# A vision-transformer tower on one core: five float32 projections computed as three products of rounded parts, with a part of the middle steps one position later

## The chip, the core and the metric

The kernel runs on one core of one Trainium2 chip. The metric is the device time of one execution in microseconds (us); lower is better. Five engines of the core work side by side, each through its own instructions in order, and wait for each other through semaphores: TensorE (PE: matmuls and transposes; PEld is its weight load), VectorE (DVE), ScalarE (ACT), GpSimd (POOL) and SyncE (SP), which here issues nearly all DMAs.

## The reference

Sixteen gray edge images of 256 rows by 256 columns are made from the input, a class row is put ahead of each, and two layers follow:

```python
h = tok(x, scharr)                                   # gray, two 3x3 convolutions, abs, sum / 2
h = concatenate([cls_tok, h], axis=1)                # 16 x 257 x 256
h = h + attn(layernorm(h), W_qkv, W_out)             # layer 1: 16 heads of 16, causal window of 128
h = h + ffn_block(layernorm(h), ln1_w, ln2_w, wqkv, wo, gate_w, w13, w2)   # layer 2

# layer 1:   qkv = x @ W_qkv; softmax(mask(q k^T / 4)) v; @ W_out
# layer 2:   h = rmsnorm(x) * ln1_w; qkv = h @ wqkv^T; rope(q), rope(k)
#            x = x + attention(q, k, v) @ wo^T       # 16 query heads, 4 key heads, causal
#            h = rmsnorm(x) * ln2_w; top 2 of 8 experts by softmax(h @ gate_w^T)
#            out = x + sum over the 2 experts of w2(silu(w1 h) * w3 h) * weight
```

Everything is float32. The projections this text is about are those of layer 1's queries (q1), keys (k1), values (v1) and output (out1), and layer 2's qkv (qkv2).

## The kernel before

The work has two parts. In the first, all images go through the edge image, both attentions and the choice of experts; in the second, 72 tiles of 128 tokens go through the experts. The second part is not touched.

In the first part an attention of one image is a *run* of eight head pairs (p = 0 to 7). A run writes its pairs' steps in a fixed order: `s` (scores of rows, for the maxima), `st` (scores transposed, for the exponentials), `pv` (times the values), `mt` (maxima turned). Each pair has two places, 2p and 2p+1, at which steps of *other* images stand: place 2p comes after the pair's `s`, `pv` and `mt` and before its `st`, place 2p+1 behind its `st`. So `st2` stands between places 4 and 5, and the scores `s` of pair 3 and then place 6 follow. The tables `FRONT`, `MIDDLE`, `BACK`, `EDGES` and `IMAGE` (lines 274 to 279) name these steps by place. In the steady state two runs alternate: one carries BACK (end of layer 2 of an earlier image), FRONT (layer 1's norm and projections) and IMAGE (gray parts); the other carries MIDDLE (layer 1's output to layer 2's rope) and EDGES (convolutions `conv0`, `conv1` and their sum and statistics, `sum1`). One pair of such runs is one image. Each engine is given the steps in this one order, with only its own share of each.

A projection goes like this. TensorE turns the normed rows (`tr_y1`, `tr_o1`, `tr_y2`, line 1028) into a PSUM bank, ScalarE copies the bank into `yT` (line 825, 128x512), and TensorE multiplies by the weights: `project_T` for q1 and k1 (line 1036), `project` for v1 and out1 (line 1046), `project_qkv2` (line 1136). These are plain float32 matmuls, and the profile counts two instructions for each. The scores (lines 1065, 1072, 1124, 1126) and convolutions (line 1014) already work on operands rounded to fp32r, with a high and a low part where accuracy wants it; such a matmul is one instruction.

The two projection outputs that matter for VectorE: out1 is read by `sum2` (line 1548 and statistics, then POOL's power at line 686), `norm2` and `hn` (line 1574) make the rows that `tr_y2` turns; `rope` (VectorE 1586 to 1590, POOL 716 to 720) follows qkv2, and `qk2` turns its result (line 1150). In the other run `sum3` (lines 1601 to 1609) reads layer 2's output projection out2, which stands at place 4 beside `tr_y1`. `s` has a VectorE share of two maxima (lines 1478 to 1483) and, every second pair, the negated maxima (1488, 1493). VectorE works through all this strictly in the written order.

Two banks, 6 and 7, serve all steps other than the attention's own in turn; the next user of a bank waits until the reader of the last has counted it read.

## Time and profile before

| | |
|---|---|
| timed runs | 1534.1, 1538.56, 1541.37 us; median 1538.56 |
| profiled execution | 1530.15 us, span of its trace 1528.2 us |
| mean granted TensorE clock | 0.955 of 2.4 GHz |
| busy: PE, PEld, DVE, ACT, POOL | 1319.9, 1064.5, 887.1, 556.5, 388.2 us |
| first part, steady state | 212 to 974 us of the span, 13 images |
| experts | from about 1100 us |

The span is the time from the first to the last instruction of the trace; the profiled execution's own time is 1.95 us longer. A matmul's start is recorded when the engine takes it up, and ends are modelled, so the spacing of a row of matmuls is read from the starts, not from the mean duration.

### The profile page before, as it was taken

The page shows a single profiled execution, that of the slowest core. Times are in us where ns is not written, and L with a number is a line of the kernel's source. Part 1 is how long each engine was busy: PE and PEld are TensorE (multiplying, and loading weights), DVE is VectorE, ACT ScalarE, POOL GpSimd, SP SyncE. Part 2 cuts the span into 40 slices and gives each one's busy share as a digit, 9 for nine tenths or more (in the row PEclk, how much of TensorE's full clock was granted, in tenths as well). Part 3 has the DMA queues.
Part 4 walks back from the last instruction along what each step waited for, and adds up shares of the span by engine and source line. Part 5 has one row for each costly group of instructions (what it writes and reads, how often), then busy time and mean ns, then how long its engine had stood idle before and what let it go on. Part 6 is the DMA issues. An engine that isn't in the chain of part 4 may idle for free.

```text
span 1528.2 us, 28948 instructions
## 1 busy us (share of the span) xinstructions
PE 1319.9 (86%) x9511; PEld 1064.5 (70%) x9512; DVE 887.1 (58%) x3141; ACT 556.5 (36%) x1001; POOL 388.2 (25%) x541
## 2 busy tenths in 40 slices
PE   0577799999999999999999998867279999999994
PEld 0465677778777777777778777655168888888883
DVE  4346577777777776776777776735823333333331
ACT  1133244444444444444444444434422222222221
POOL 6002022123123122122122122122423333333332
PEclk9799899999999999999999999977589999999997
DMA  3331524524534534444344344226333332222324
GB/s 125 84 99 43 153 68 127 157 73 121 156 86 122 143 99 122 119 118 126 104 129 130 90 112 120 62 68 215 127 100 52 50 51 49 49 49 49 49 49 131
DMA packets 74007, 151.92 MB, mean 99 GB/s; under 512 B 12315, under 2 KB 51916, under 8 KB 70252
## 3 DMA queue, kind: packets, MB, share of 16 engines
q1 hardware_dynamic: 60222, 131.77, 30.0%
q0 software_dynamic: 13680, 18.77, 7.1%
q8 instruction: 64, 1.05, 0.3%
q14 instruction: 41, 0.34, 0.1%
HBM read 96.99 MB, written 55.33 MB: 100 GB/s over the span
## 4 chain that ended last, share of the span: by engine, by line
PE 65%; DVE 9%; DMA 9%; SPq 5%; ACT 5%; issue 4%; POOL 2%; POOLq 0%; DVEq 0%; ACTq 0%
PE unit L1243 6%; PE bank L1243 6%; PE unit L1123 5%; DMA qst<-shift 4%; PE bank L1099 4%; PE bank L1046 4%; PE bank L1014 4%; PE bank L1036 4%; ACT prob L843 4%; PE unit L1258 4%; PE bank L1258 3%; PE unit L1124 3%; PE bank L1136 3%; DMA qd<-qhl 3%; SPq L551 3%
## 5 line engine op out<-in xcount | busy, mean ns | idle before, releaser
L843 ACT ACTIVATE prob<-unit 128x768 f32<-128x768 f32 x256 | 207.8, 812 | 203.0 <-PE unit L1126 196.1
L1124 PE MATMUL unit<-qst,kst 128*128 128x256 f32 x512 | 201.4, 422 | 0.0
L1123 PE MATMUL unit<-mask_t,identb 128*128 128x384 bf16 x512 | 172.9, 338 | 26.4 <-DMA qst<-shift 21.8
L1483 DVE TENSOR_REDUCE mx<-unit 128x2 f32<-128x512 f32 (+1 forms) x256 | 175.5, 685 | 3.5 <-PE unit L1072 2.5
L1072 PE MATMUL unit<-kst,qst 128*128 128x256 f32 (+1 forms) x512 | 159.6, 370 | 0.0
L1071 PE MATMUL unit<-mask_s,identb 128*128 128x256 bf16 (+1 forms) x512 | 138.7, 289 | 4.2 <-DVE mx L1483 3.7
L1478 DVE COPY scls<-bank 128x2 f32<-128x2 f32 x256 | 39.9, 156 | 149.9 <-PE bank L1065 148.1
L446 POOL TENSOR_TENSOR idle<-small 128x1 f32<-128x1 f32 x159 | 30.0, 189 | 376.7 <-DMA acc<-yo,orow 169.1
L1099 PE MATMUL bank<-prob,v 128*17 128x256 f32 (+1 forms) x2048 | 110.7, 335 | 13.0 <-ACT prob L843 6.3
L776 POOL DMA_INDIRECT acc<-yo,orow x72 | 112.6, 1564 | 12.1 <-issue 2.8
L1126 PE MATMUL unit<-qst,kst 128*128 128x128 f32 x512 | 115.1, 225 | 0.0
L1065 PE MATMUL bank<-kst,qst 128*128 128x130 f32 x512 | 110.0, 297 | 0.0
L1124 PEld LDWEIGHTS unit<-qst,kst 128*128 128x128 f32 x512 | 102.6, 200 | 7.1 <-issue 3.4
L1479 DVE TENSOR_REDUCE mx<-bank 128x2 f32<-128x260 f32 x256 | 107.1, 418 | 0.0
L1072 PEld LDWEIGHTS unit<-kst,qst 128*128 128x128 f32 x512 | 105.7, 206 | 0.0
L1243 PE MATMUL unit<-w13h,xT 128*128 x288 | 100.0, 408 | 1.0 <-DVE xT L1734 1.0
L1243 PE MATMUL bank<-w13h,xT 128*128 x288 | 99.2, 405 | 0.5 <-issue 0.2
L1126 PEld LDWEIGHTS unit<-qst,kst 128*128 128x128 f32 x512 | 99.2, 194 | 0.0
L1739 DVE TENSOR_TENSOR sg<-sg,unit 128x512 f32<-128x512 f32 x36 | 24.8, 688 | 119.7 <-ACT sg L927 119.7
L1739 DVE TENSOR_TENSOR sg<-sg,bank 128x512 f32<-128x512 f32 x36 | 24.8, 688 | 119.6 <-ACT sg L927 119.6
L825 ACT ACTIVATE shift<-bank 8x256 f32<-8x256 f32 x128 | 47.0, 367 | 124.6 <-PE bank L1082 124.6
L1099 PEld LDWEIGHTS bank<-prob,v 128*17 128x17 f32 x2048 | 47.5, 97 | 60.9 <-ACT prob L843 25.8
(271 smaller groups left out, 2984.8 us busy)
## 6 DMA issues: line engine op xcount, KB each, us to landing
qst<-qd SPq DMA_DIRECT2D x124, 256.0 KB
qd<-qhl SPq DMA_DIRECT2D x32, 512.0 KB, 2.9
kst<-kd SPq DMA_DIRECT2D x60, 258.0 KB, 5.5
xin<-in_x SPq DMA_DIRECT2D x32, 384.0 KB, 6.6
xt<-hs SPq DMA_DIRECT2D x72, 132.0 KB, 2.1
kd<-khl SPq DMA_DIRECT2D x16, 516.0 KB, 3.9
w13l<-in_w SPq DMA_DIRECT2D x8, 1024.0 KB, 8.4
kst<-kd SPq DMA_DIRECT2D x64, 64.5 KB, 2.9
```

Source lines behind the costliest of these rows:

```text
L776: pool.indirect_dma_start(out=acc, in_=yo[n][:], in_offset=None, compute_op=ALU.add, out_offset=bass.IndirectOffsetOnAxis(ap=orow[n][:, 0: ...
L843: act.activation(prob[p % 4][:], unit[1][:, :, 0:TC], ACT.Exp).then_inc(sem("exp"), 1)
L1065: ins = pe.matmul(near[:, u * QC:(u + 1) * QC], qst[held][:, n, 0:P], kst[held][:, key_place(n, a), 0:QC], start=False, stop=(u == 1))
L1071: pe.matmul(bank[u][:, skip:KC], identb[:], mask_s[:, a, QC + skip:SC], start=True, stop=False)
L1072: ins = pe.matmul(bank[u][:, skip:KC], qst[held][:, n, P:2 * P], kst[held][:, key_place(n, a), skip:KC], start=False, stop=True)
L1099: ins = pe.matmul(bank[5][32 * j:32 * j + HD + 1, c + t * P:c + 2 * P], z.v[a][:, t, h // rep], w[:, t * 2 * P:2 * P + t * P], start=(t == ...
L1123: pe.matmul(o[:, 0:TC], identb[:], mask_t[:, a], start=True, stop=False)
L1124: pe.matmul(o[:, 0:2 * P], kst[held][:, key_place(n, a), 2:P + 2], qst[held][:, n], start=False, stop=False)
L1126: ins = pe.matmul(o[:, 2 * P:TC], kst[held][:, key_place(n, a), P + 2:KC], qst[held][:, n, P:2 * P], start=False, stop=True)
L1243: ins = pe.matmul(bank[2 + 2 * n + half][:], xT[n][:, part, k * P:(k + 1) * P], w[:, bass.ds(e, 1), k, half * FFN:(half + 1) * FFN], start ...
L1479: dve.tensor_reduce(z.mx[:, 0, heads], near, AX.X, ALU.max).then_inc(sem("max"), 1)
L1483: dve.tensor_reduce(z.mx[:, 1, heads], far[:, :, skip:KC], AX.X, ALU.max).then_inc(sem("max"), 1)
```

## The change

Each of the five projections' weights is held as two tensors, the weight rounded to fp32r (`h`) and the rest (`l`). The turned rows are held in two parts as well: ScalarE writes `yT_high`, and a new VectorE step (`ly1`, `lo1`, `ly2`: `rows_low`) writes `yT_low` = rows minus `yT_high`. Each product w·y is then w_h·y_h + w_l·y_h + w_h·y_l, three fp32r matmuls in place of one float32 matmul. TensorE's wait for the rows is now for VectorE's step, which also frees the bank. `yT_high` and `yT_low` are single buffers shared by all images; out2 and the gate's logits keep float32 with a third, shared buffer `yT`. In MIDDLE, out1 and sum2, norm2, hn, tr_y2 and qkv2 stand one place later; rope stays at 13 and qk2 at 15.

At the start the weights are split: ScalarE rounds them (`w_low`, and with `cls_scale` the others), VectorE makes the rests (`w_low`, `cls_low`); VectorE's earlier copies that reordered the columns of `w_qkv1` (lines 1313, 1314) are gone, since ScalarE writes in the new order. Both weights of qkv arrive by two DMAs each, 18 constants in all. The class row's products use both parts of these weights in float32, so twice as many matmuls. The class row's residual has no buffer of its own any more and is stored early by SP (`class_saved`); GAP only moves where the experts' buffers lie.

```diff
         edgew = sb(A, "edgew", [70, 2, P], F32R)
         lnw = sb(A, "lnw", [P, 2, KT])
-        w_qkv1 = sb(A, "w_qkv1", [P, KT, 3 * D])
-        w_out1 = sb(A, "w_out1", [P, KT, D])
-        w_qkv2 = sb(A, "w_qkv2", [P, KT, 384])
+        w_qkv1 = [sb(A, f"w_qkv1{c}", [P, KT, 3 * D], F32R) for c in "hl"]
+        w_out1 = [sb(A, f"w_out1{c}", [P, KT, D], F32R) for c in "hl"]
+        w_qkv2 = [sb(A, f"w_qkv2{c}", [P, KT, 384], F32R) for c in "hl"]
+        yT_high = sb(A, "yT_high", [P, KT, 2 * P], F32R)
+        yT_low = sb(A, "yT_low", [P, KT, 2 * P], F32R)
         w_out2 = sb(A, "w_out2", [P, KT, D])
...
+        yT = sb(A, "yT", [P, KT, 2 * P])
         late(slots[1])
...
         EDGES = {7: ["conv0", "conv1"], 9: ["sum1"]}
-        FRONT = {4: ["norm1", "tr_y1"], 6: ["q1", "lq1", "k1"], 9: ["lk1"], 15: ["v1"]}
-        MIDDLE = {2: ["o1", "n1"], 4: ["tr_o1"], 5: ["out1", "sum2"], 6: ["norm2"], 7: ["hn"], 8: ["tr_y2"],
-                  10: ["qkv2"], 13: ["rope"], 15: ["qk2", "low2"]}
+        FRONT = {4: ["norm1", "tr_y1"], 5: ["ly1"], 6: ["q1", "lq1", "k1"], 9: ["lk1"], 15: ["v1"]}
+        MIDDLE = {2: ["o1", "n1"], 4: ["tr_o1"], 5: ["lo1"], 6: ["out1", "sum2"], 7: ["norm2"], 8: ["hn"], 9: ["tr_y2"],
+                  10: ["ly2"], 11: ["qkv2"], 13: ["rope"], 15: ["qk2", "low2"]}
...
             return mixed
-        FIRST = ([(1, 0, x) for x in ("gray", "gray_h", "gray_l", "cls_norm", "conv0", "cls_turn", "conv1", "cls_qkv", "sum1", "norm1",
-                                      "cls_keys", "tr_y1", "q1", "lq1", "k1", "lk1", "queries0", "keys0", "v1", "cls_scale")]
+        FIRST = ([(1, 0, x) for x in ("gray", "gray_h", "gray_l", "cls_norm", "conv0", "cls_turn", "w_low", "conv1", "cls_qkv", "sum1", "norm1",
+                                      "cls_keys", "tr_y1", "ly1", "q1", "lq1", "k1", "lk1", "queries0", "keys0", "v1", "cls_scale", "cls_low")]
...
                               .rearrange("p o (f y x) -> p (o f) y x", f=2, y=3)),
-                             (small[:], c_small), (ident[:], c_ident), (w_qkv1[:], wqkv1),
+                             (small[:], c_small), (ident[:], c_ident), *((raw_qkv1[k], wqkv1[:, k]) for k in range(KT)),
...
+            def first_weights_rounded(i, s):
+                for k in range(KT):
+                    act.activation(w_qkv1[0][:, k, 0:4 * P].rearrange("p (m d h) -> p m d h", m=4, d=HD),
+                                   raw_qkv1[k][:, 0:4 * P].rearrange("p (m h d) -> p m d h", m=4, d=HD), ACT.Copy)
+                    ins = act.activation(w_qkv1[0][:, k, 4 * P:], raw_qkv1[k][:, 4 * P:], ACT.Copy)
+                ins.then_inc(sem("w_high"), 1)
+
+            def other_weights_rounded(i, s):
+                for k in range(KT):
+                    act.activation(w_qkv2[0][:, k], raw_qkv2[k], ACT.Copy, scale=lnw[:, 0, k:k + 1])
+                act.activation(w_out1[0][:], raw_out1[:], ACT.Copy).then_inc(sem("w_high"), 1)
+
...
+            def rows_high(i, s, g):
+
+                act.wait_ge(*written(i, s, g))
+                act.activation(yT_high[:], full(i, s, g), ACT.Copy).then_inc(sem(f"{g}_high"), 1)
...
+                pe.wait_ge(sem("w_qkv1"), 1)
                 cmm("qkv", "trc",
-                    [(fc[:, 0:D], [(fk[k], w_qkv1[:, k, 2 * D:3 * D]) for k in range(KT)])]
-                    + [(fd[:, m * P:(m + 1) * P], [(w_qkv1[:, k, D + m * P:D + (m + 1) * P], fk[k]) for k in range(KT)])
+                    [(fc[:, 0:D], [(fk[k], w[:, k, 2 * D:3 * D].bitcast(F32)) for w in w_qkv1 for k in range(KT)])]
+                    + [(fd[:, m * P:(m + 1) * P], [(w[:, k, D + m * P:D + (m + 1) * P].bitcast(F32), fk[k])
+                                                   for w in w_qkv1 for k in range(KT)])
...
+            def levels(w, s):
+
+                return (w[0], yT_high), (w[1], yT_high), (w[0], yT_low)
+
             def project_T(i, s, g, w, c0):
                 g_free(pe, i, s, g)
                 for m in range(2):
                     for k in range(KT):
-                        ins = pe.matmul(gbank(i, s, g)[:, m * 2 * P:(m + 1) * 2 * P],
-                                        w[:, k, c0 + m * P:c0 + (m + 1) * P], slots[s].yT[:, k],
-                                        start=(k == 0), stop=(k == KT - 1))
+                        for n, (part, rows) in enumerate(levels(w, s)):
+                            ins = pe.matmul(gbank(i, s, g)[:, m * 2 * P:(m + 1) * 2 * P],
+                                            part[:, k, c0 + m * P:c0 + (m + 1) * P], rows[:, k],
+                                            start=(k == 0 and n == 0), stop=(k == KT - 1 and n == 2))
                 ins.then_inc(sem("g_written"), 1)
...
-            queries_keys = ra[:].rearrange("p n c -> p (n c)")[:, 0:4 * P]
-            for k in range(KT):
-                link(dve.tensor_copy(queries_keys, w_qkv1[:, k, 0:4 * P]))
-                link(dve.tensor_copy(w_qkv1[:, k, 0:4 * P].rearrange("p (m d h) -> p m d h", m=4, d=HD),
-                                     queries_keys.rearrange("p (m h d) -> p m d h", m=4, d=HD)))
-
...
+            def first_weights_low(i, s):
+                dve.wait_ge(sem("w_high"), 1)
+                for k in range(KT):
...
+                                           ALU.subtract))
+                    link(dve.tensor_tensor(w_qkv1[1][:, k, 4 * P:], raw_qkv1[k][:, 4 * P:], w_qkv1[0][:, k, 4 * P:].bitcast(F32),
+                                           ALU.subtract))
...
+            def other_weights_low(i, s):
+                dve.wait_ge(sem("w_high"), 2)
+                for k in range(KT):
+                    link(dve.scalar_tensor_tensor(out=w_qkv2[1][:, k], in0=raw_qkv2[k], scalar=lnw[:, 0, k:k + 1],
+                                                  in1=w_qkv2[0][:, k].bitcast(F32), op0=ALU.mult, op1=ALU.subtract))
+                link(dve.tensor_tensor(w_out1[1][:], raw_out1[:], w_out1[0][:].bitcast(F32), ALU.subtract))
+                dve.memset(idle[:, 2:3], 0.0).then_inc(sem("scaled_w"), 1)
...
+            def rows_low(i, s, g):
+                dve.wait_ge(sem(f"{g}_high"), i * 2 + s + 1)
+                dve.tensor_tensor(yT_low[:], full(i, s, g), yT_high[:].bitcast(F32), ALU.subtract).then_inc(read_sem(i, s, g), 1)
```

In the order below the names are tensors, and the line numbers of the changed kernel differ: L1028 is L1060 there, L1061 to L1072 are L1108 to L1119, L1123 to L1126 are L1170 to L1173, L1136 is L1184, L1574 is L1639, L1525 is L1586, L1478 to L1493 are L1539 to L1554.

TensorE, the run with MIDDLE, from the turned maxima (`nm`) at pair 4 to qkv2, before and after:

```order
L1082 MATMUL bank<-ident,nm 8x128 x2
L1028 MATMUL bank<-ident,row 128x128 x4
L1123 MATMUL unit<-mask_t,identb 128x384
L1124 MATMUL unit<-qst,kst 128x256
L1126 MATMUL unit<-qst,kst 128x128
...
L1061 MATMUL bank<-mask_s,identb 128x260
L1065 MATMUL bank<-kst,qst 128x130 x2
...
L1072 MATMUL unit<-kst,qst 128x256
L1136 MATMUL bank<-w_qkv,yT 128x384 x4
L1123 MATMUL unit<-mask_t,identb 128x384
L1124 MATMUL unit<-qst,kst 128x256
```

```order
L1129 MATMUL bank<-ident,nm 8x128 x2
L1170 MATMUL unit<-mask_t,identb 128x384
...
L1060 MATMUL bank<-ident,row 128x128 x4
L1108 MATMUL bank<-mask_s,identb 128x260
...
L1170 MATMUL unit<-mask_t,identb 128x384
L1171 MATMUL unit<-qst,kst 128x256
...
L1184 MATMUL bank<-w_qkv2h,yT_high 128x384
L1184 MATMUL bank<-w_qkv2l,yT_high 128x384
L1184 MATMUL bank<-w_qkv2h,yT_low 128x384
```

The transposes of the rows stand behind the pair's transposed scores, and qkv2 behind those of the next pair; qkv2's eight instructions (x4 matmuls here) have become twelve.

VectorE, the same run, from norm2's last row to pair 6, before and after (`row` is hn, `hf` begins sum1, the rows left out are its statistics):

```order
L1574 TENSOR_SCALAR row<-y,rr 128x256 x2
L1478 COPY scls<-bank 128x2
L1479 TENSOR_REDUCE mx<-bank 128x2
L1483 TENSOR_REDUCE mx<-unit 128x2
L1525 TENSOR_TENSOR hf<-hf,tmpf 128x512
...
L1478 COPY scls<-bank 128x2
L1479 TENSOR_REDUCE mx<-bank 128x2
L1483 TENSOR_REDUCE mx<-unit 128x2
L1488 TENSOR_SCALAR nm<-mx 128x2x4
L1493 SCALAR_TENSOR_TENSOR nm<-mx,nm 128x2x4
```

```order
L1544 TENSOR_REDUCE mx<-unit 128x2
L1639 TENSOR_SCALAR row<-y,rr 128x256 x2
L1586 TENSOR_TENSOR hf<-hf,tmpf 128x512
...
L1539 COPY scls<-bank 128x2
L1540 TENSOR_REDUCE mx<-bank 128x2
L1544 TENSOR_REDUCE mx<-unit 128x2
L1549 TENSOR_SCALAR nm<-mx 128x2x4
L1554 SCALAR_TENSOR_TENSOR nm<-mx,nm 128x2x4
L1600 TENSOR_TENSOR yT_low<-bank,yT_high 128x512
L1539 COPY scls<-bank 128x2
```

hn has moved behind the maxima of pair 4's scores, so that it now precedes sum1 directly, and `yT_low` stands behind sum1 and the maxima of the next scores.

VectorE, the other run, around place 5 (`va` and `res` are the end of sum3), before and after:

```order
L1606 SCALAR_TENSOR_TENSOR va<-vb,st 128x2
L1609 TENSOR_TENSOR res<-y,h 128x512
L1478 COPY scls<-bank 128x2
L1479 TENSOR_REDUCE mx<-bank 128x2
L1483 TENSOR_REDUCE mx<-unit 128x2
```

```order
L1671 SCALAR_TENSOR_TENSOR va<-vb,st 128x2
L1676 TENSOR_TENSOR res<-y,h 128x512
L1600 TENSOR_TENSOR yT_low<-bank,yT_high 128x512
L1539 COPY scls<-bank 128x2
L1540 TENSOR_REDUCE mx<-bank 128x2
L1544 TENSOR_REDUCE mx<-unit 128x2
```

The new row stands behind the whole of sum3 and ahead of the next maxima.

## Rows read from the trace of the kernel before

**Rows 1.** The page: each engine's busy time, share of the span, instructions.
```profile
PE 1319.9 (86%) x9511; PEld 1064.5 (70%) x9512; DVE 887.1 (58%) x3141; ACT 556.5 (36%) x1001; POOL 388.2 (25%) x541
```
**Rows 2.** Busy time by stretch; columns: stretch, us, PE, PEld, DVE, ACT, POOL, clock, DMA.
```profile
212.00:974.00 762.00, 718.44 (x6163) 585.16 (x6161) 561.80 (x2031) 342.08 (x610) 165.63 (x233) 1.00 0.42 117
```
**Rows 3.** What PE waited for in 212 to 974: total us, times, longest.
```profile
PE unit L1123 <- DMA qst<-shift: 15.2, 14, 1.5
PE bank L1046 <- ACT yT L825: 9.6, 14, 0.7
```
**Rows 4.** Timeline of PE, run with MIDDLE: start, duration, instruction.
```profile
418.00 0.33 PE L1123 MATMUL unit<-mask_t,identb 128*128 128x384 bf16 x1
...
418.85 2.00 PE L1046 MATMUL bank<-w_out,yT 128*128 128x256 f32 x8
420.68 0.27 PE L1061 MATMUL bank<-mask_s,identb 128*128 128x260 bf16 x1
...
421.46 0.34 PE L1123 MATMUL unit<-mask_t,identb 128*128 128x384 bf16 x1
...
430.72 2.75 PE L1136 MATMUL bank<-w_qkv,yT 128*128 128x384 f32 x8
433.30 0.33 PE L1123 MATMUL unit<-mask_t,identb 128*128 128x384 bf16 x1
...
434.00 0.28 PE L1061 MATMUL bank<-mask_s,identb 128*128 128x260 bf16 x1
```
**Rows 5.** Timeline of DVE, the same run.
```profile
426.18 0.62 DVE L1574 TENSOR_SCALAR row<-y,rr 128x256 f32<-128x256 f32 x2 [0.86 <-POOL rr L686]
427.42 0.16 DVE L1478 COPY scls<-bank 128x2 f32<-128x2 f32 x1 [0.62 <-PE bank L1065]
...
428.51 0.68 DVE L1525 TENSOR_TENSOR hf<-hf,tmpf 128x512 f32<-128x512 f32 x1
...
431.85 0.17 DVE L1493 SCALAR_TENSOR_TENSOR nm<-mx,nm 128x8 fp32r<-128x8 f32 x1
```
**Rows 6.** Timeline of ACT, the same run: the copy of out1's rows.
```profile
418.20 0.60 ACT L825 ACTIVATE yT<-bank 128x512 f32<-128x512 f32 x1
```
**Rows 7.** Lines of DVE by shape in 212 to 974: a low part of 516 columns.
```profile
L1449 DVE TENSOR_TENSOR gray_l<-gray_raw,gray_h 128x516 fp32r<-128x516 f32 x12 | 8.2, 686 | 0.0
```
**Rows 8.** The chain that ended last, same run: start, us, what.
```profile
424.73 2.12 PE bank L1014 x9
...
427.20 0.17 PE bank L1065 x2
...
427.50 0.12 PE unit L1072
```
**Rows 9.** Timeline of PE, run with FRONT.
```profile
394.06 3.62 PE L1036 MATMUL bank<-yT,w_qkv 128*128 128x256 f32 x16
397.51 0.33 PE L1123 MATMUL unit<-mask_t,identb 128*128 128x384 bf16 x1
```
**Rows 10.** Timeline of DVE, run with FRONT: the ends of sum3.
```profile
391.33 0.69 DVE L1601 TENSOR_TENSOR y<-y,bank 128x512 f32<-128x512 f32 x1 [0.25 <-PE bank L1046]
...
393.40 0.69 DVE L1609 TENSOR_TENSOR res<-y,h 128x512 f32<-128x512 f32 x1
```
**Rows 11.** Timeline of all engines at the start.
```profile
2.59 0.43 SPq L502 DMA_DIRECT2D w_qkv<-in_wqkv  x1
...
29.34 0.42 DVE L1313 COPY ra<-w_qkv 128x512 f32<-128x512 f32 x1
...
31.50 0.15 DVE L1320 COPY rr<-small 128x1 f32<-128x1 f32 x1
...
44.50 1.05 PE L956 MATMUL unit<-yT,w_qkv 128*128 128x128 f32 x8
44.53 0.69 DVE L1525 TENSOR_TENSOR hf<-hf,tmpf 128x512 f32<-128x512 f32 x1 [7.30 <-ACT tmpf L816]
...
48.20 0.63 PE L1028 MATMUL bank<-ident,yf 128*128 128x128 f32 x4 [2.65 <-DVE yf L1533]
```

More of the change, by code:

```diff
@@ L280, in vit_tower @@
         IMAGE = {4: ["gray", "gray_h"], 7: ["gray_l"]}
-        LAST_MIDDLE = {0: ["o1"], 1: ["n1", "tr_o1"], 2: ["out1"], 3: ["sum2"], 4: ["norm2"], 5: ["hn"], 6: ["tr_y2"], 7: ["qkv2"],
+        LAST_MIDDLE = {0: ["o1"], 1: ["n1", "tr_o1"], 2: ["lo1", "out1"], 3: ["sum2"], 4: ["norm2"], 5: ["hn"], 6: ["tr_y2"], 7: ["ly2", "qkv2"],
                        8: ["rope"], 10: ["qk2", "low2"], 11: ["queries_end", "keys_end"]}
@@ L901, in _ @@
                                                   gbank(i, s, g)[:, 0:2 * P].rearrange("p (k q) -> p k q", k=2))
-            for g in ("tr_y1", "tr_o1", "tr_y2", "tr_o2", "tr_x"):
-                share[g] = lambda i, s, g=g: take(i, s, g, slots[s].yT[:], full(i, s, g))
+            for g in ("tr_y1", "tr_o1", "tr_y2"):
+                share[g] = lambda i, s, g=g: rows_high(i, s, g)
+            for g in ("tr_o2", "tr_x"):
+                share[g] = lambda i, s, g=g: take(i, s, g, yT[:], full(i, s, g))
             for a in range(2):
@@ L1135, in project_qkv2 @@
                     for k in range(KT):
-                        ins = pe.matmul(gbank(i, s, g)[:, 0:384], slots[s].yT[:, k, t * P:(t + 1) * P], w_qkv2[:, k],
-                                        start=(k == 0), stop=(k == KT - 1))
+                        for n, (part, rows) in enumerate(levels(w_qkv2, s)):
+                            ins = pe.matmul(gbank(i, s, g)[:, 0:384], rows[:, k, t * P:(t + 1) * P], part[:, k],
+                                            start=(k == 0 and n == 0), stop=(k == KT - 1 and n == 2))
                     ins.then_inc(sem("g_written"), 1)
@@ L1169, in project_out @@
                 pe.wait_ge(*read(i, s, f"tr_o{a + 1}"))
-                project(i, s, f"out{a + 1}", (w_out1, w_out2)[a], 0)
+                if a == 0:
+                    project(i, s, "out1", w_out1, 0)
+                else:
+                    project_whole(i, s, "out2", w_out2)
             def logits(i, s):
```

72 lines of the change are left out of this document (47 added, 25 removed).

## The prediction

> **What bounds the kernel now.** I read the page first. TensorE is busy 86% of the span, the next engine 58% [rows 1]; but both are means over parts with different limits, so I asked for the stretches. In the steady state of the first part TensorE is busy 718.4 of 762 us, at a granted clock of 1.00, which is 2.4 GHz [rows 2]. That stretch holds 13 images, 58.6 us each; about 3.4 us of each are idle. VectorE is busy 561.8 of the same 762 us, so it is no bound by its sum, but it is three quarters full and works in written order, so a new step of it can be late where the steps ahead of it are dense. The list of TensorE's waits is short: for the DMA that brings the maxima's rows (15.2 us) and for ScalarE's copy ahead of a product (9.6 us, of out2 for the most part) are the largest [rows 3]. So columns saved on TensorE are time saved only as long as what TensorE waits for does not come later, and the question is what VectorE's new step does at three places of each image. For that I laid the timelines of both engines beside each other in one image and moved them as the new order does.
>
> **The price of a product.** A float32 matmul of 256 columns is two instructions; the 16 of q1 and k1 take 394.06 to 397.51, 3.45 us or 0.216 each [rows 9]. v1 and out1 have eight each, 1.73 us by that; out1 is seen at 418.85 to 420.68, 1.83. qkv2's eight of 384 columns take 430.72 to 433.30, 2.58 [rows 4]. An image pays 9.6 us. The change issues 48 rounded matmuls of 256 columns and 12 of 384. No row shows a chain of exactly that. The nearest from one side is L1072, 256 columns with rounded weights, 0.12 us on the chain; from the other L1014, nine of 512 columns in 2.12, 0.236 each [rows 8]; less 256 columns at 2.4 GHz (0.107) that is 0.129. I take 0.125, and for 384 columns 0.178 (0.12 and 0.236, each moved by 128 columns). The sum is 48 x 0.125 + 12 x 0.178 = 8.1 us, a saving of 1.45 us for an image. Below it can't be cheaper than its columns, 0.107 and 0.160: 7.1 us. Above, the two of 130 columns at L1065 take 0.17, 0.085 each, 0.031 over their columns of 0.054 [rows 8]; with that on top, 0.138 and 0.191, it is 8.9 us.
>
> The rows say that three rounded products are cheaper than one float32 product, by a sixth rather than by a quarter. The Trainium skill, "TensorE: Matmul & The Clock Gate", sections on the back-to-back gap and on LDWEIGHTS, gives columns / 2.4 GHz + 2.5 ns for a matmul and columns / 1.2 GHz for a weight load, 107 ns for 128, that runs beside it, and says that fast weight load is not for float32. By that a matmul of 256 columns would just cover its load at 0.109, and an image would pay 7.2 us; my total below would be 12 us less. The trace has such chains only at other widths, and they are dearer than this rule makes them.
>
> **out1, one place later.** The rows' copy ends at 418.80 [rows 6] and out1 starts at 418.85 [rows 4]: a handover of 0.05. VectorE's low part is a subtraction of 512 columns, 0.69 by L1449 [rows 7]. It would run 418.85 to 419.54 and release TensorE at 419.59. TensorE meanwhile has pair 2's transposed scores (0.70, as 433.30 to 434.00) and now also pair 3's scores (0.78, as 420.68 to 421.46) [rows 4], from 418.00 to 419.48. The move hides the new step but for 0.1 us. Twelve matmuls end at 421.09, where before the same work ended at 421.46: 0.37 us gained.
>
> **qkv2, one place later.** Here the order on VectorE decides. hn used to run at 426.18, before pair 4's maxima, in time that VectorE had free. Now it stands behind these maxima; then sum1, the next maxima and their negation, and only then `yT_low`. Before, that row runs without a hole from 427.42 to 432.02 (431.85 + 0.17), 4.60 us [rows 5]. With hn (0.62) and the low part (0.69) in it, and small gaps, it is 5.9 us. Its start hangs on TensorE's scores and so moves by the 0.37: 427.05 to 432.95, and qkv2 may start at 433.00. TensorE would be there at 430.72 - 0.37 + 0.70 (pair 5's transposed scores, now ahead of it) = 431.05. It waits 1.95 us. Twelve matmuls of 0.178 end at 435.14; before, the same work was done at 434.00 [rows 4]. The run loses 1.1 us. ScalarE's part doesn't decide: its copy has one exponential ahead of it and VectorE is later still. norm2 now waits for POOL's power directly behind sum2, but hn is held by the maxima anyway. rope keeps its place, its results come about 1 us later, as TensorE does, so qk2 gets no new wait; I count nothing there, and nothing for the queues of SP and POOL, whose chains all start from steps that shift together.
>
> **q1, same place.** `ly1` stands behind sum3, which waits for out2 and runs from 391.33 to 394.09 [rows 10]. The low part then takes until 394.81 and q1 starts at 394.86, where it started at 394.06 [rows 9]: 0.8 us of waiting. q1 and k1 take 24 x 0.125 = 3.0 for 3.45, so the place loses 0.35. v1, at place 15, has its operands long since and gains 0.23. The DMA wait ahead of this place is not shortened; its chain starts in the run before.
>
> **The sum.** An image loses 1.1 + 0.35 - 0.23, about 1.2 us: 1.45 saved in matmuls, 2.8 added in waits, 0.1 of handovers lost. For 13 images that is 16 us. At the edges: the two copies L1313 and L1314 and their repeats go, 29.34 to 31.50 [rows 11], 2.2 us; two more constants cost two issues of 0.43, 0.9; the weights' rounding and rests stand ahead of sum1 on VectorE, which moves it from 44.53 by about 2 us (four subtractions, 2.2 us by the rows' rates, behind ScalarE's); the class row's product, 43.6 to 45.5 with the low clock's rate, is doubled and stands between that and the transposes at 48.20, another 0.6, and `ly1` with the class's copies 1.3: with q1 and k1 shorter, 1.5 us net. In the first and last runs TensorE waits for each of five such steps, and each pays 0.75 for the low part less 0.25 to 0.45: 2 us. The last MIDDLE in the loop has no sum1, and gives about 1 back. Together 3 us. The total is +18 or +19 us. On the profiled execution, 1530.15, that is 1549; the median of the runs lies 8.4 us above that execution, and 1538.56 + 18 gives **1556 us**, 1.1% slower. By the bounds of a product alone the change is between 13 x 0.2 + 3 = +5 us and 13 x 2.0 + 3 = +29 us: 1544 to 1568.
>
> **The rivals.**
> - *The waits are hidden and the matmuls' saving stays.* This takes VectorE being ahead of where I put it by 2 us at qkv2. For it: VectorE is busy only 74% of the stretch, and out1's step is hidden indeed. Against it: at that place its row has no hole between 427.42 and 432.02. 13 x -1.45 + 3 = -16: 1522 us. It decides from the point where `yT_low` ends before 431.05 in this image. Chance 0.12.
> - *Half of the waiting is taken up elsewhere*, by holes that TensorE has anyway (the DMA wait of 15.2 us, ScalarE's 9.6 [rows 3]). For it: 3.4 us of an image are idle today. Against it: those waits hang on chains that start at TensorE's own steps. 13 x (1.2 - 1.4) + 3, about 0: 1539 us. Chance 0.14.
> - *The weight loads don't hide behind 256 columns*, or the compiler makes more than one instruction of a rounded product, so that the change doesn't do what it says: at 0.214 and 0.267 each, 13.5 us for an image, +5.4 on top of mine, 70 us more: 1626 us. Against it is the 0.12 of L1072. Chance 0.04.
> - *My case*: 0.70.
>
> **Numbers.** A measurement of this kernel can tell about 0.5% (8 us) from no change. Within my case the lower bound of a product reaches a little into that; I give it 0.05. Slower by over 0.5%: 0.65 + 0.04, rounded to 0.7; within: 0.14 + 0.05, with a share for noise 0.18; faster: 0.12. The range that holds 8 in 10 reaches below my bound (1544) into the second rival, 1535, and above to 1570, and leaves out the first and the third.
>
> **What would show it.** In the changed kernel's trace: TensorE waiting at qkv2 for DVE `yT_low` 13 times for about 2 us; at q1 for the same for about 0.8; at out1 hardly. The starts of q1's twelve 0.12 to 0.13 apart. TensorE's busy time in the steady state about 19 us less, its stretch 16 us longer. VectorE about 33 us busier (48 low parts of 0.69). If the wait at qkv2 is under 0.7 us, my reading of VectorE's row is wrong, and if the waits are there while the time is not longer, then TensorE was not the bound that the windows say.

## The result, and where the time went

The changed kernel takes 1556.3 us (median), the kernel before 1539.6 in the same group of runs. The ratio is 1.012 with a 95% interval of 1.009 to 1.016; a second group, run for the experiments, gave 1.011 (1.007 to 1.014). So it is slower by 1.1 to 1.2%, some 17 us, where 1556 us and +18 were forecast.

The page of the changed kernel, its span and the busy time, share and instructions of each engine, answers [rows 1]:

```profile
span 1554.3 us, 29690 instructions
PE 1313.0 (84%) x9851; PEld 1083.2 (70%) x9852; DVE 927.8 (60%) x3191; ACT 561.7 (36%) x1008; POOL 388.2 (25%) x541
```

TensorE (PE) has 340 matmuls more and is busy 6.9 us less; VectorE (DVE) is busy 40.7 us more. The kernel got longer while its busiest engine got less busy: the time went into waiting. These are TensorE's waits in the changed kernel's thirteen images of the loop, from one qkv2 of the loop to the one thirteen images later (total us, times, longest); the list of before, [rows 3], has the first and the third of them, and neither of the two with `yT_low`:

```profile
PE unit L1170 <- DMA qst<-shift: 19.7, 16, 3.2
PE bank L1184 <- DVE yT_low L1600: 19.6, 13, 1.5
PE bank L1093 <- ACT yT L845: 8.9, 13, 0.7
PE bank L1129 <- DVE khl L1527: 8.8, 13, 0.7
PE bank L1073 <- DVE yT_low L1600: 2.8, 6, 0.8
```

L1184 is qkv2: thirteen waits of 1.5 us for VectorE's low part. L1073 is q1: six waits, 2.8 us together. L1084, out1, isn't in the list: there is no wait. The same stretch by busy time, first the changed kernel and then the kernel before (stretch, us, PE, PEld, DVE, ACT, POOL, clock, DMA):

```profile
209.45:985.07 775.62, 705.24 (x6415) 593.58 (x6415) 593.75 (x2069) 342.67 (x608) 165.70 (x233) 0.99 0.41 114
```
```profile
196.20:956.23 760.03, 717.16 (x6157) 584.20 (x6156) 561.44 (x2031) 341.18 (x609) 166.58 (x235) 1.00 0.42 117
```

From trace to trace the span grew by 26.1 us (1528.2 to 1554.3), and the starts of qkv2 divide it: +13.2 up to the second qkv2 (196.2 to 209.4), +15.6 in the thirteen images of the loop, +1.7 in the image behind them, and -4.4 from its qkv2 to the end. A second trace of the changed kernel has +12.8, +10.4, +3.0 and -3.1. The trace of before lies 9 us under its median, the first trace of the changed kernel at its own, so some 9 of the 26 us belong to that one execution of before; which stretch they are in can't be told from one trace.

In the loop an image went from 58.6 us (median of thirteen) to 59.2, only 0.6 more. The rest of the loop's growth is four long images in the first trace (59.80, 60.20, 61.00 and 63.45) and three in the second (59.50, 60.00, 60.09).

**qkv2 in one image.** TensorE in the changed kernel: start, duration, instruction; in brackets the idle time ahead and what ended it.

```profile
445.58 0.22 PE L1173 MATMUL unit<-qst,kst 128*128 128x128 f32 x1
447.31 0.44 PE L1184 MATMUL bank<-w_qkv2h,yT_high 128*128 128x384 f32 x1 [1.51 <-DVE yT_low L1600]
447.58 0.34 PE L1184 MATMUL bank<-w_qkv2l,yT_high 128*128 128x384 f32 x1
```

And VectorE ahead of it, from pair 4's maxima on:

```profile
441.63 0.16 DVE L1539 COPY scls<-bank 128x2 f32<-128x2 f32 x1 [1.88 <-PE bank L1112]
...
442.72 0.61 DVE L1639 TENSOR_SCALAR row<-y,rr 128x256 f32<-128x256 f32 x2
443.25 0.68 DVE L1586 TENSOR_TENSOR hf<-hf,tmpf 128x512 f32<-128x512 f32 x1
...
445.17 0.15 DVE L1539 COPY scls<-bank 128x2 f32<-128x2 f32 x1
...
446.57 0.68 DVE L1600 TENSOR_TENSOR yT_low<-bank,yT_high 128x512 fp32r<-128x512 f32 x1
```

The row is the predicted one, without a hole: maxima, hn (442.72), sum1 (443.25), the next maxima (445.17), the low part. It takes 5.6 us (441.63 to 447.25) and qkv2 starts 0.06 later. The idle time at qkv2 understates what the wait costs: the last matmul before it would have been followed after 0.06 us, so the loss from start to start is 447.31 - 445.64 = 1.7 us, and the first of qkv2's matmuls then takes 0.27 instead of 0.17. An idle time on TensorE is counted from the modelled end of a matmul whose tail the next one would have overlapped.

### The profile page after: what moved, and what is told of

The parts are those of the page before. It is cut to its first block, busy times and chain, and to the rows that moved or that the text cites. A ratio compares the mean times of both kernels' runs of the same rounds, so it can differ in the third digit from the quotient of the medians.

```text
span 1554.3 us, 29690 instructions
## 1 busy us (share of the span) xinstructions
PE 1313.0 (84%) x9851; PEld 1083.2 (70%) x9852; DVE 927.8 (60%) x3191; ACT 561.7 (36%) x1008; POOL 388.2 (25%) x541
## 4 chain that ended last, share of the span: by engine, by line
PE 60%; DVE 16%; DMA 7%; issue 5%; ACT 5%; SPq 4%; POOL 2%; POOLq 0%; DVEq 0%; ACTq 0%
PE unit L1294 6%; PE bank L1294 6%; PE unit L1170 4%; PE bank L1046 4%; PE bank L1146 4%; PE unit L1309 3%; DMA qst<-shift 3%; PE bank L1073 3%; PE bank L1309 3%; PE bank L1084 3%; ACT prob L863 3%; PE unit L1171 2%; PE bank L1184 2%; DVE mx L1544 2%; PE unit L1118 2%
## 5 line engine op out<-in xcount | busy, mean ns | idle before, releaser
L1170 PE MATMUL unit<-mask_t,identb 128*128 128x384 bf16 x512 | 173.5, 339 | 29.5 <-DMA qst<-shift 25.4
L1119 PE MATMUL unit<-kst,qst 128*128 128x256 f32 (+1 forms) x512 | 161.6, 374 | 0.0
L1539 DVE COPY scls<-bank 128x2 f32<-128x2 f32 x256 | 39.4, 154 | 170.4 <-PE bank L1112 170.3
L1173 PE MATMUL unit<-qst,kst 128*128 128x128 f32 x512 | 114.9, 224 | 0.0
L1119 PEld LDWEIGHTS unit<-kst,qst 128*128 128x128 f32 x512 | 107.3, 209 | 0.0
L1173 PEld LDWEIGHTS unit<-qst,kst 128*128 128x128 f32 x512 | 99.3, 194 | 0.0
L1108 PE MATMUL bank<-mask_s,identb 128*128 128x260 bf16 x256 | 74.5, 291 | 16.5 <-DMA kst<-kd 13.1
```

What stands on the lines that cost most here:

```text
L1119: ins = pe.matmul(bank[u][:, skip:KC], qst[held][:, n, P:2 * P], kst[held][:, key_place(n, a), skip:KC], start=False, stop=True)
L1170: pe.matmul(o[:, 0:TC], identb[:], mask_t[:, a], start=True, stop=False)
L1173: ins = pe.matmul(o[:, 2 * P:TC], kst[held][:, key_place(n, a), P + 2:KC], qst[held][:, n, P:2 * P], start=False, stop=True)
```

## The experiments

All times are ratios to the kernel before, run on the same chip beside them. "The period" is the median time of an image in the loop, from qkv2 to qkv2.

**The low parts taken away.**

```diff
-                return (w[0], yT_high), (w[1], yT_high), (w[0], yT_low)
+                return (w[0], yT_high), (w[1], yT_high), (w[0], yT_high)
-                act.activation(yT_high[:], full(i, s, g), ACT.Copy).then_inc(sem(f"{g}_high"), 1)
+                act.activation(yT_high[:], full(i, s, g), ACT.Copy).then_inc(read_sem(i, s, g), 1)
-                     "ly1": ..., "lo1": ..., "ly2": ...
```

> The changed kernel without the low part of the rows: the third product of each projection reads the rows' high part again, so that TensorE has the same number of matmuls, and VectorE has no subtraction for the rows (48 of 0.69 us less); what it leaves out is the rows' rest in the five projections. Theory A (matmuls save 1.7 us of an image, waits for the low part cost 2.3): no wait at qkv2 and q1 in the loop, a period of about 57.2 us instead of 59.3, and at the edges 4 to 6 us less; the time 1556 - 27 - 5 = 1524. Theory B (half or more of what the matmuls save is lost in the granted clock or in the waits for the DMA): 1535 or more, with a sum of waits for the DMA above 25 us in the 13 images.

Measured: 0.983 (0.980 to 0.987), 1510.7 us; period 56.8. In the loop no wait for a low part is left, and the wait for the DMA is 14.0 us. This splits the change. The low parts cost 1.011 - 0.983, 2.8% or 42 us, more than twice the whole loss; in the traces it is 33 to 38 us of the loop and 10.5 to 10.9 up to the second qkv2 (198.6 against 209.0 and 209.4). Without them the rounded products win. The forecast of 1524 was too high: the start lost 10 us to the low parts, where 4 to 6 were expected for the edges, and the loop 33 to 38, where 27 were expected. The first wait in its list for the loop:

```profile
PE unit L1170 <- DMA qst<-shift: 14.0, 15, 1.4
```

**The move alone.** The kernel before, with float32 products, and only the order of the change:

```diff
-        MIDDLE = {..., 5: ["out1", "sum2"], 6: ["norm2"], 7: ["hn"], 8: ["tr_y2"], 10: ["qkv2"], ...
+        MIDDLE = {..., 6: ["out1", "sum2"], 7: ["norm2"], 8: ["hn"], 9: ["tr_y2"], 11: ["qkv2"], ...
```

> The kernel before with only the move: out1, norm2, hn, layer 2's transposes and qkv2 one place later, all products in float32. Theory A: VectorE's row at qkv2 has hn in it but no low part and qkv2 doesn't need the maxima, only the copied transposes; no new wait of TensorE, the time within 3 us of the kernel before, 1539. Theory B (the move itself costs, as rope and what follows come later): 5 to 10 us slower, with more waiting at the products of probabilities or at the turned scores that stand behind rope.

Measured: 0.9945 (0.992 to 0.997), period 58.2. Neither theory: the move is a gain of its own, 0.5%. In the trace it is 0.25 us of an image on average and 0.4 at the median; the prediction had 0.37 for out1's place. Against this kernel, the one without low parts is 1.1% or 17 us faster, and in the loop 756.7 - 737.6 = 19.1 us, 1.47 us of an image: that is about what the cheaper matmuls bring to the time.

**The low part of layer 2 ahead of the maxima.**

```diff
-                  10: ["ly2"], 11: ["qkv2"], ...
+                  11: ["qkv2"], ...
+        LOW2 = {9: ["ly2"]}
-  ... (1, 1, MIDDLE), (2, 1, EDGES), ...
+  ... (1, 1, MIDDLE), (2, 1, EDGES), (1, 1, LOW2), ...
```

> The changed kernel with layer 2's low part (ly2) one place earlier on VectorE: right behind sum1 and ahead of pair 5's maxima and their negation, which stood before it (0.41 + 0.68 + 0.17 + 0.17 us). Theory A (the row of VectorE ahead of the low part sets when qkv2 may start): the 1.5 us that TensorE waits at qkv2 shrink to 0.2 to 0.4 in each of the 13 images in the loop, and the time falls by 14 to 17 us, to about 1541. Theory B (the image's period is set by the chain of maxima and their DMA, and the wait at qkv2 only shows slack): the wait at qkv2 falls too, but the wait for the DMA of the shift rows grows by nearly as much, from 1.2 us of an image to 2 or more, since pair 5's maxima are 0.7 us later; the time falls by less than 4 us.

Measured: 1.001 (0.999 to 1.003), 1537.5 us; period 57.9. One step of 0.7 us, moved ahead of four that take 1.4, gives back 1.0%, 15 to 17 us. Its waits in the loop:

```profile
PE unit L1171 <- DMA qst<-shift: 16.3, 15, 2.8
...
PE bank L1074 <- DVE yT_low L1601: 4.7, 10, 0.7
PE bank L1185 <- DVE yT_low L1601: 2.3, 13, 0.2
```

qkv2 (L1185) waits 0.2 instead of 1.5 us, and the wait for the DMA did not take its place (16.3 us, against 19.7 and 17.1 in the two traces of the changed kernel); q1 (L1074) waits 4.7 us in all instead of 2.8 and 3.3. The row of VectorE is shown as the cause.

**The old places with the new products.**

```diff
-        MIDDLE = {..., 5: ["lo1"], 6: ["out1", "sum2"], 7: ["norm2"], 8: ["hn"], 9: ["tr_y2"], 10: ["ly2"], 11: ["qkv2"], ...
+        MIDDLE = {..., 5: ["lo1", "out1", "sum2"], 6: ["norm2"], 7: ["hn"], 8: ["tr_y2"], 9: ["ly2"], 10: ["qkv2"], ...
```

> The changed kernel with layer 1's output projection and what follows back at the places they have in the kernel before (tr_o1 4, lo1 and out1 5, norm2 6, hn 7, tr_y2 8, ly2 9 ahead of sum1, qkv2 10). Theory A (only the order of VectorE decides): out1 waits for its low part by about 0.6 us, less the 0.1 it waits now, and qkv2 hardly waits, since the low part stands ahead of sum1 and of the maxima; an image is about 1.0 us shorter than in the changed kernel, 13 us, 1543. Theory B (the move is what makes the three products worth while): both places wait for the low part, 0.7 us and 1.5 us or more, and the kernel is 8 us slower than the changed one, 1564.

Measured: 1.005 (1.003 to 1.007), 1542.9 us; period 58.45. In the loop out1 (L1084) waits in twelve images of thirteen, qkv2 doesn't:

```profile
PE bank L1084 <- DVE yT_low L1600: 6.6, 12, 0.7
```

Theory A, and its 1543 us. The place of the low part in VectorE's order matters more than the move. But the move is worth something here too: the kernel with the low part ahead and the new places was 1.001, this one is 0.35% above it (to 0.3% either way) and slower than the kernel before.

**The changed kernel again.**

> The changed kernel as it is, run again beside the others of this group, for a narrower interval and a second trace. Expected 1554 where the kernel before has 1535 (1.012). In its first trace four of the 13 periods in the loop were 0.6 to 4.3 us longer than the rest (59.2), each with a long wait for the DMA of the shift rows, and in three of them the granted clock fell behind it. Theory A (the DMA's own scatter): in this trace the long periods are at other images, and their number differs. Theory B (something fixed in the program): the same images are long again, by the same amounts.

Measured: 1.011 (1.007 to 1.014), 1556.1 us. The long images are mostly the same ones: the fourth after the second qkv2 is 59.80 and 59.50 in the two traces, the seventh 60.20 and 60.00, the eleventh 63.45 and 60.09; only the ninth, 61.00, has no counterpart (59.21). So something fixed makes them late, but not by a fixed amount. In the first trace the granted clock fell in two of the four, the ninth and the eleventh (the expectation counted three), in the second in none of its three. The eleventh shows what that costs. TensorE in the first trace, and in the second:

```profile
826.65 0.50 PE L1170 MATMUL unit<-mask_t,identb 128*128 128x384 bf16 x1 [3.15 <-DMA qst<-shift]
827.27 0.54 PE L1170 MATMUL unit<-mask_t,identb 128*128 128x384 bf16 x1
829.40 0.41 PE L1073 MATMUL bank<-yT_high,w_qkv1h 128*128 128x256 f32 x1
829.61 0.41 PE L1073 MATMUL bank<-yT_high,w_qkv1l 128*128 128x256 f32 x1
```
```profile
822.85 0.34 PE L1170 MATMUL unit<-mask_t,identb 128*128 128x384 bf16 x1 [2.50 <-DMA qst<-shift]
823.20 0.34 PE L1170 MATMUL unit<-mask_t,identb 128*128 128x384 bf16 x1
824.34 0.28 PE L1073 MATMUL bank<-yT_high,w_qkv1h 128*128 128x256 f32 x1
824.46 0.28 PE L1073 MATMUL bank<-yT_high,w_qkv1l 128*128 128x256 f32 x1
```

In the first trace the granted clock is 0.50, the lower of its two levels (1.2 GHz), from 825.8 to 832.7 us, and q1's matmuls start 0.21 apart; in the second it stays at 1.00 behind the wait of 2.50 us, and they start 0.12 apart as ever. The first image is 3.4 us longer than the second, of which 0.65 are the longer wait; the other 2.7 go with the clock. The length of the wait alone doesn't decide it: in the ninth image of the first trace the clock fell at 706.4, behind a wait of 1.92 us. What makes the DMA late in these images stays open.

**hn ahead too.**

```diff
-                  ... 7: ["norm2"], 8: ["hn"], 9: ["tr_y2"], ...
+                  ... 7: ["norm2", "hn"], 8: ["tr_y2"], ...
```

> ly2 ahead of pair 5's maxima as before, and besides hn at place 7 directly behind norm2, where VectorE is idle for 1.9 us, and layer 2's transposes at place 8; qkv2 stays at place 11. Theory A (the row of VectorE from pair 4's maxima on is what is left of the wait): the 0.2 us that are left at qkv2 vanish and the maxima of pair 5 come 0.6 us earlier; an image is 0.2 to 0.6 us shorter than with ly2 ahead alone (57.9), 3 to 8 us, to 1531 to 1535. Theory B (with qkv2's wait at 0.2 us there is nothing more to gain here): the period stays at 57.8 to 57.9 and the time within 2 us of the 1537.5 of that kernel.

Measured: 0.998 (0.9955 to 0.9999), 1535.3 us; period 57.76, 0.13 us less than with ly2 ahead alone. qkv2's last 0.2 us of waiting are gone; the wait at the transposes of hn's rows grew from 1.7 to 2.5 us. Between the theories: the difference to that kernel is 0.35%, with 0.3% of uncertainty to either side. The loop's sums (754.7 and 752.1 us) can't settle it: the four kernels below that have the same loop as that one, and differ from it in the start alone, take 751.0 to 754.6. Their medians can: 57.86 to 57.90 in all five, against 57.76. In the loop this kernel is faster than float32 with the move alone (57.76 against 58.20); it loses more than that in the start, where its second qkv2 comes at 205.3 us against 196.1.

**The start, two steps earlier.**

```diff
-  FIRST = ... "gray_l", "cls_norm", "conv0", "cls_turn", "w_low", "conv1", ...
+  FIRST = ... "gray_l", "cls_norm", "w_low", "conv0", "cls_turn", "conv1", ...
-        FIRST_MIDDLE = {..., 2: ["lo1", "out1"], ...
+        FIRST_MIDDLE = {..., 2: ["out1"], ...
-  ... (2, 0, THIRD_FRONT), ...
+  ... (2, 0, THIRD_FRONT), (1, 0, {1: ["lo1"]}), ...
```

> ly2 ahead of pair 5's maxima, and in the start two steps earlier: the rounding of the first weights and their rests directly behind the class row's norm, where ScalarE is idle from 32.4 to 39.1 and VectorE from 35.1 to 42.6 us; and the first image's lo1 ahead of the maxima of the pair, behind which it waits 2.3 us. Theory A (the start's 12 us are waits in VectorE's and ScalarE's order): the first q1 starts near 50 instead of 54.0, the first out1 waits under 1 us, and the second qkv2 comes at 202 to 203 instead of 208.1; the time falls by 5 to 6 us, to 1532. Theory B (the start's loss is the doubled class product and the lower granted clock): the first q1 comes 1 us earlier or less, the second qkv2 at 206 or later, the time within 2 us.

Measured: 0.9945 (0.992 to 0.997), 1530.0 us. The first q1 starts at 48.2 and the second qkv2 at 197.6, 10.5 us earlier than with ly2 ahead alone (208.1), twice what was expected. Two separate kernels share it out.

> ly2 ahead as before, and of the start's two steps only the first: the rounding of the first weights and their rests behind the class row's norm, in time that ScalarE and VectorE have free. With both steps the second qkv2 came at 197.6 instead of 208.1. Theory A (the weights' rests are the larger part, and their delay runs through the whole start): the first q1 at 48.2, the first out1 of layer 1 (138.7 without the steps) at 132 to 133, still with 2.3 us of waiting, the second qkv2 at 199.5 to 201. Theory B (lo1's place is the larger part, since a longer idle time of TensorE there also lowers the granted clock afterwards): the second qkv2 at 203 or later, with the clock of 105 to 208 as low as without the steps (0.91 and 0.84).

Measured, the weights' step alone: 0.9956 (0.994 to 0.997), second qkv2 at 203.2.

> ly2 ahead as before, and of the start's two steps only the second: the first image's lo1 ahead of the pair's maxima instead of behind them. Theory A (the place is worth its wait, no more): out1 waits 0.9 instead of 2.3 us, the second qkv2 comes at 206 to 207 instead of 208.1. Theory B (it is the larger part of the 10.5 us): at 204 or earlier, with a higher granted clock between 105 and 208.

Measured, lo1's step alone: 1.000 (0.997 to 1.003), second qkv2 at 207.1. By the times the weights' step is worth 0.56% of the kernel and lo1's 0.11%, each to about 0.3% either way; the second is not told from nothing. (In the single traces, 4.9 and 1.0 don't add up to 10.5. The trace with both was 1.8 us earlier at the first q1 already, though the two kernels are the same up to there, and had a granted clock of 0.97 between 105 and 165 us where the one with the weights' step alone had 0.91.) The class product shows how the weights' step costs more than itself. TensorE in the changed kernel:

```profile
45.76 2.08 PE L984 MATMUL unit<-w_qkv1h,yT 128*128 128x256 f32 x4 [4.11 <-DVE idle L1409]
47.62 1.91 PE L984 MATMUL unit<-w_qkv1l,yT 128*128 128x256 f32 x4
...
51.92 0.60 PE L1060 MATMUL bank<-ident,yf 128*128 128x128 f32 x4
54.01 0.38 PE L1073 MATMUL bank<-yT_high,w_qkv1h 128*128 128x256 f32 x1 [1.48 <-DVE yT_low L1600]
```

and with both steps earlier:

```profile
41.51 1.03 PE L985 MATMUL unit<-w_qkv1h,yT 128*128 128x256 f32 x4
42.37 1.03 PE L985 MATMUL unit<-w_qkv1l,yT 128*128 128x256 f32 x4
...
44.57 0.61 PE L985 MATMUL unit<-yT,w_qkv1l 128*128 128x128 f32 x4
46.07 0.63 PE L1061 MATMUL bank<-ident,yf 128*128 128x128 f32 x4 [0.89 <-DVE yf L1595]
48.19 0.58 PE L1074 MATMUL bank<-yT_high,w_qkv1h 128*128 128x256 f32 x1 [1.48 <-DVE yT_low L1601]
```

TensorE waited 4.1 us for the weights' rests, and the clock fell in that wait: it is 0.50 from 44.2 to 51.0 us, and 1.00 in the other trace from 37.5 to 47.7. The same four matmuls take 2.08 us behind the wait and 1.03 without it, and the class product 6.3 us (45.76 to 52.09) instead of 3.7 (41.51 to 45.18). Not all of that is won: in the other trace the clock falls at 47.7, in the second of two waits (0.89 and 1.48 us), and stays low to 51.2, so that there it is q1 whose matmuls start 0.21 apart. The low stretch is 3.4 us long instead of 6.8.

**The class row's product by the high parts alone.**

```diff
-  ... for w in w_qkv1 for k in range(KT)])] ...
+  ... for w in w_qkv1[:1] for k in range(KT)])] ...
```

> ly2 ahead as before, start as in the changed kernel, but the class row's first product with the high parts of the weights alone; left out is the product of the class row with their rests. It is as many matmuls as in the kernel before. Theory A (the doubling costs what stands between the class product and the transposes, up to the point where yf is ready, 49.2): the first q1 comes at 51.3 to 51.6 instead of 54.0, and the second qkv2 1 to 3 us earlier than 208.1. Theory B (TensorE would only wait for the next thing): q1 less than 1 us earlier.

Measured: 0.998 (0.9965 to 1.000); the first q1 at 51.8 (2.2 us earlier), the second qkv2 at 203.4 (4.8 earlier). Theory A: the doubled product costs what stands between it and q1, at the low clock. Behind q1 the traces spread by 2 to 3 us from one execution to the next, so the other 2.6 us are not put down to it. By the times, beside the kernel with ly2 ahead (1.001), it is worth 0.3%, with 0.3% of uncertainty to either side.

**All of it, and ly1 ahead of sum3.**

```diff
+        LOW1 = {5: ["ly1"]}
-  ... (0, 1, KEYS[1]), (0, 0, BACK), ...
+  ... (0, 1, KEYS[1]), (1, 1, LOW1), (0, 0, BACK), ...
```

> All of it together: ly2 and hn ahead, both steps of the start, and in the loop layer 1's ly1 ahead of sum3 on VectorE. Theory A (the waits are independent of each other, each worth what its move gives): the wait at q1 (0.36 us of an image) vanishes too, the period is 57.3 to 57.6, the time 1525 to 1529, 0.5% under the kernel before. Theory B (sum3 comes later by the wait for ScalarE's copy and the steps behind it, xn and the logits, take the loss): q1's wait is gone but TensorE waits at xn's transposes, and the period is not under 57.8; 1531 or more.

Measured: 0.992 (0.989 to 0.995), 1527.1 us; period 57.7. The fastest kernel here that computes the whole, ahead of both kernels of the case. But ly1's place gives nothing. Its waits in the loop:

```profile
PE unit L1172 <- DMA qst<-shift: 16.7, 18, 1.6
...
PE bank L1062 <- DVE qhl L1529: 2.4, 7, 0.6
```

q1's wait for the low part is gone from the list, a wait of 2.4 us for q's low part has come, and the one for the DMA is 1.3 longer than with hn and ly2 ahead (15.4); the loop takes 751.8 us against 752.1. Theory B has the mechanism there (the loss is taken behind q1, though not at xn), theory A the total, by the start.

**Float32 in the order that suited the rounded parts.** The cut is against the kernel with the move alone.

```diff
-                  ... 7: ["norm2"], 8: ["hn"], 9: ["tr_y2"], 11: ["qkv2"], ...
+                  ... 7: ["norm2", "hn"], 8: ["tr_y2"], 10: ["qkv2"], ...
```

> The float32 kernel in as good an order as I can give it: out1 one place later as in the run with the move alone (0.9945 of the kernel before), but hn directly behind norm2 and the transposes and qkv2 back at 8 and 10. It asks whether rounded parts win once both have their best order (the rounded one: 0.9922). Theory A (qkv2 never waited in float32, so hn's place gives nothing): period 58.2 in the loop as with the move alone, 0.994 to 0.996. Theory B (part of the gain of the move was qkv2's later place): the period goes back to 58.4 or more, 0.998 to 1.000.

Measured: 0.999 (0.997 to 1.001). By the times the move's gain of 0.5% went when the transposes and qkv2 were put back, which theory A denied; so it is not shown to be out1's place. How it went stays open. The trace has 58.33 as the period (58.20 with the move alone), and two images of 63.0 and 61.9 us; the waits for the DMA in them were 2.9 and 2.2 us, and the clock fell at both. How often that happens may be most of the difference; one trace can't say. Float32's best here is the move alone, 0.9945; the rounded parts' best, 0.992, has an interval that overlaps it. Which of the two arithmetics wins at its best order is not shown.

## Why the prediction came out, step by step

The total was met, and the place of the largest wait with it. Several of its terms were not, and they cancelled: 16 us in the loop and 3 at the edges were forecast, the traces have 10 to 16 in the loop, 13 in the start, 2 to 3 in the last image and 3 to 4 less behind it. That the number came out to the microsecond is luck; the mechanism at qkv2 is not.

- **The price of a product.** q1's matmuls start 0.12 apart (824.34 and 824.46 in the rows above) against the 0.125 taken, and qkv2's later ones 0.17 against 0.178. From start to start the five projections take 125 us of the loop before, and 103 in the kernel without low parts: 1.7 us saved of an image against 1.45 forecast. In the changed kernel itself they take 106 (second trace), since the first matmul behind a wait is longer, so 1.5 are left. The Trainium skill, "TensorE: Matmul & The Clock Gate", section on the back-to-back gap, gives columns / 2.4 GHz + 2.5 ns for an isolated gap, an estimate of 0.109 us for 256 columns, and for streams of weight loads and matmuls about 0.081 us at 128 columns and 0.131 at 512. The trace agrees with neither: these chains run at 0.12 for 256 columns and 0.17 for 384.
- **out1.** Hidden, as forecast: no wait of it in the loop. Its place in the start is another matter, below.
- **qkv2.** The mechanism and the row were right. The wait is 1.7 us from start to start, not 1.95: the row of VectorE is 5.6 us, not 5.9, since hn and the low part each overlap the step ahead of them by about 0.1.
- **q1.** 0.8 us were forecast; it waits 0.22 us of an image on average and in seven of thirteen not at all. The step that failed is "The DMA wait ahead of this place is not shortened": it is not, but it hides the low part. The low part ends at its own time, and TensorE reaches q1 later or earlier by its wait for the DMA two steps ahead: in the images where q1 waits, the two waits are 1.13 + 0.23, 1.03 + 0.33, 0.90 + 0.46, 0.57 + 0.78, 0.79 + 0.56 and 0.92 + 0.44, each time 1.35 or 1.36. The low part hides in a hole that was there. The second rival, half of the waiting in existing holes, was right at this place and wrong at qkv2. And the image that was read for the forecast was not a typical one. Its row for that wait in the kernel before:

```profile
392.56 0.34 PE L1123 MATMUL unit<-mask_t,identb 128*128 128x384 bf16 x1 [0.84 <-DMA qst<-shift]
```

  0.84 us is the shortest of the thirteen there; they run up to 1.53, with a mean of 1.13.
- **The image.** +0.6 us at the median, not +1.2: saved 1.5, waited 1.7 at qkv2 and 0.2 at q1, given by the move 0.25 to 0.4, plus small waits at rope's rows and the DMA. Thirteen times 0.6 is 8 us; with the long images the loop's traces show +10 to +16, forecast were 16.
- **The edges.** This is the term that was mis-sized most: +3 forecast, +13 up to the second qkv2. At q1 of the first image the delay is 4.5 us (49.5 to 54.0), where 1.5 were taken (the terms named there add up to 2.2). sum1 is not what was missed: it moved by 1.2 us (44.53 to 45.69), for 2 forecast, and its rows were ready for the transposes at 49.2. The class product was. It stood behind the weights' rests, whose first row is

```profile
42.59 1.02 DVE L1403 TENSOR_TENSOR w_qkv1l<-prob,w_qkv1h 128x512 fp32r<-128x512 f32 x1 [7.53 <-ACT w_qkv1h L818]
```

  They took 3.0 us on VectorE, not 2.2: the turned ones, which are read and written with a stride, take 1.02 us each, where 512 columns in a row take 0.69. So the product started at 45.8 instead of 43.6 and ran until 51.9. The prediction read it before (43.6 to 45.5) as running at the low clock's rate and only doubled it. But the granted clock there was 1.00; in the changed kernel it was 0.50, and the product takes 6.3 us for 1.9. Further on I priced each low part by its own length and did not lay out VectorE's order as I had done in the loop. It is dense there too. VectorE ahead of the first out1:

```profile
134.76 0.42 DVE L1500 TENSOR_SCALAR gray_raw<-xin 128x512 f32<-128x512 f32 x1
...
136.55 0.15 DVE L1539 COPY scls<-bank 128x2 f32<-128x2 f32 x1
...
137.96 0.68 DVE L1600 TENSOR_TENSOR yT_low<-bank,yT_high 128x512 fp32r<-128x512 f32 x1
```

  and TensorE:

```profile
136.03 0.36 PE L1119 MATMUL unit<-kst,qst 128*128 128x256 f32 x1
138.70 0.39 PE L1084 MATMUL bank<-w_out1h,yT_high 128*128 128x256 f32 x1 [2.31 <-DVE yT_low L1600]
```

  The copied rows were there at 136.25; the low part stood behind gray and the maxima and ended at 138.64. One place cost 2.3 us where 0.75 less the matmuls' saving was taken. The clock has a part in it as well. These are like stretches of the kernel before and of the changed one, in the columns used above:

```profile
100.00:155.20 55.20, 41.71 (x319) 31.62 (x311) 30.55 (x104) 19.97 (x38) 9.59 (x14) 1.00 0.24 78
```
```profile
105.00:165.60 60.60, 45.47 (x352) 36.51 (x351) 32.94 (x108) 21.31 (x40) 9.55 (x14) 0.92 0.23 71
```

  From the first q1 to the second qkv2 TensorE is at the lower of its two levels for 34 us in the kernel before, 51 in the changed one and 27 in the one without low parts. How much of the 10.5 to 10.9 us of the low parts is this, and how much the waits themselves, is not separated by any run here.
- **The end.** -3 to -4 us from the last qkv2 on, not forecast. In the fourteen traces of this case this stretch takes 517.6 to 525.2 us, 522.0 in the kernel before and 517.6 and 518.9 in the changed one. It goes with the clock: in the seven traces in which TensorE is at the lower level for 77 to 89 us of this stretch it takes 517.6 to 520.9, in the seven with 99 to 115 us it takes 522.0 to 525.2, and kernels with rounded parts stand in both groups. So these 3 to 4 us are not shown to come from the change.
- **What would have shown it wrong.** TensorE's busy time in the loop fell by 12 and 14 us, not 19; VectorE's grew by 32, as forecast (33). The first differs because a matmul behind a wait counts longer, the first of qkv2 0.44 instead of 0.34, and, in the first trace, because of the low clock in two images.

## What to carry to other kernels

Splitting an operand into rounded parts moves work from the matmul to the engine that makes the parts, and there the place in its order is worth more than the price of the step: the same 0.7 us cost 1.7 us behind the maxima, 0.2 ahead of them, and nothing where TensorE had a hole. Lay out that engine's order at every place where the new part is waited for, in the start as well as in the loop, in more than one image, and look up the granted clock of each row whose duration you carry over. And judge a move and a change of arithmetic apart: here the move was worth -0.5%, the cheaper products -1.1%, the low parts +2.8%.

## What the runs showed of the hardware that was not expected

- A wait of TensorE can cost twice. Behind 4.1 us in the start the same four matmuls took 2.08 us instead of 1.03; behind 3.15 us in the loop the matmuls started 0.21 instead of 0.12 apart, with a granted clock of 0.50. It doesn't follow from the length of one wait: in the loop the clock also fell at waits of 1.92 us (changed kernel) and 2.4 us (all of it together), and did not at one of 2.50 us (changed kernel again). The Trainium skill, "TensorE: Matmul & The Clock Gate", section "HAM oscillation — how this bites in real kernels", has a wait for data throw the clock back, so that the work behind it starts slow; the rows of the start and of the first trace agree with that.
- A subtraction of 512 columns on VectorE whose output is rounded costs the same as an addition or subtraction in float32 (0.68 and 0.69 us); the one whose operands were in a permuted order took 1.02.
- Two waits in sequence share their cost: at q1 they sum to 1.35 us in each image where both are seen.
